# The last stage's three-way sum as TensorE products into PSUM

## The diff under test

GpSimd has no part in the last stage any more. TensorE multiplies x1 and the two contributions of a block with the identity matrix and sums the three products in a PSUM bank of its own for each of the 8 blocks. The product of x1 comes first and is issued for three blocks ahead; the two of the contributions follow when the block's loads are there. VectorE takes the statistics from PSUM, and ScalarE normalises from PSUM; the joining of halves, Ln, Exp, the shift, the output buffers and the stores are as before.

```diff
--- before.py
+++ after.py
@@ -1595,7 +1595,8 @@
             fst = sb6("fst", [P, NTILES, 6])
             fmean, fvar, ftmp, frs, fshift = (sb6(n, [P, NTILES]) for n in ("fmean", "fvar", "ftmp", "frs", "fshift"))
             f_load = [sem(f"f_load{n}") for n in range(NBLK)]
-            f_made, f_x, f_bn, f_join = sem("f_made"), sem("f_x"), sem("f_bn"), sem("f_join")
+            f_x, f_bn, f_join = sem("f_x"), sem("f_bn"), sem("f_join")
+            total = [c6.enter_context(nc.psum_tensor(f"total{n}", [P, TB * D], F32)) for n in range(NBLK)]
             f_rs, f_shift, f_fo = sem("f_rs"), sem("f_shift"), sem("f_fo")
             f_out = [sem(f"f_out{k}") for k in range(4)]
 
@@ -1615,12 +1616,21 @@
                 for k in range(4):
                     sp.wait_ge(f_out[k], 16 * (NBLK // 4))
 
-            @block.gpsimd
-            def _(pool):
+            @block.tensor
+            def _(pe):
+                def add_x1(n):
+                    nc.tensor.matmul(total[n][:], ident[:], y_sb[:, of_block(n), LOG:WIDE], start=True, stop=False)
+
+                for n in range(3):
+                    add_x1(n)
                 for n in range(NBLK):
-                    pool.wait_ge(f_load[n], 16 * TOPK)
-                    nc.gpsimd.tensor_tensor(made[:, 0, of_block(n), :], made[:, 0, of_block(n), :],
-                                            made[:, 1, of_block(n), :], ALU.add).then_inc(f_made, 1)
+                    pe.wait_ge(f_load[n], 16 * TOPK)
+                    for k in range(TOPK):
+                        mm = nc.tensor.matmul(total[n][:], ident[:], made[:, k, of_block(n), :].rearrange("p n d -> p (n d)"),
+                                              start=False, stop=k == TOPK - 1)
+                    mm.then_inc(f_x, 1)
+                    if n + 3 < NBLK:
+                        add_x1(n + 3)
 
             @block.scalar
             def _(act):
@@ -1640,19 +1650,16 @@
                     at_least(act, f_out[n % 4], 16 * (n // 4))
                     for t in range(TB):
                         i = n * TB + t
-                        nc.scalar.activation(fo[:, n % 4, t, :], made[:, 0, i, :], ACT.Identity,
+                        nc.scalar.activation(fo[:, n % 4, t, :], total[n][:, t * D:(t + 1) * D], ACT.Identity,
                                              scale=frs[:, i:i + 1], bias=fshift[:, i:i + 1]).then_inc(f_fo, 1)
 
             @block.vector
             def _(dve):
                 def statistics(n):
                     blk = of_block(n)
-                    dve.wait_ge(f_made, n + 1)
-                    nc.vector.tensor_tensor(made[:, 0, blk, :], made[:, 0, blk, :], y_sb[:, blk, LOG:WIDE],
-                                            ALU.add).then_inc(f_x, 1)
                     dve.wait_ge(f_x, n + 1)
-                    for t in range(n * TB, (n + 1) * TB):
-                        nc.vector.bn_stats(fst[:, t, :], made[:, 0, t, :]).then_inc(f_bn, 1)
+                    for t in range(TB):
+                        nc.vector.bn_stats(fst[:, n * TB + t, :], total[n][:, t * D:(t + 1) * D]).then_inc(f_bn, 1)
                     dve.wait_ge(f_bn, TB * (n + 1))
                     join_halves(dve, fst[:, blk], fmean[:, blk], fvar[:, blk], ftmp[:, blk], f_join, 6 * n)
 
```

## The program it belongs to

```python
def _layernorm(x, axis=-1, eps=1e-05):
    m = jnp.mean(x, axis=axis, keepdims=True)
    v = jnp.var(x, axis=axis, keepdims=True)
    return (x - m) / jnp.sqrt(v + eps)
...
    x = _layernorm(x + _L0_attn_ref(x, ...), axis=-1)                 # x1
    x = _layernorm(x + _L0_ffn_ref(x, L0_ffn_Wr, ...), axis=-1)       # the last stage: x1 + expert outputs
    return x
```

## The kernel as it stood

| what | value |
|---|---|
| time before, median of 3 | 608.31 us (607.51 to 609.6) |
| the profiled execution's own time | 609.49 us |
| its span | 607.4 us |
| busy in the span: PE, DVE, ACT, POOL | 486.5, 371.8, 258.4, 216.2 us |
| last stage, from its first load's issue to the end | 572.84 to 607.4 us |

### Profiler output for the unedited kernel

The page is one execution under the profiler, slowest core; times in us unless marked ns, Lnnn a source line. Parts: engine busy times, 40 slices in busy tenths (PEclk is TensorE's granted clock), DMA queues, the critical chain, the costliest instruction groups (busy, mean ns, idle before and its releaser), DMA issues. The chain is left out here.

```text
span 607.4 us, 12126 instructions
## 1 busy us (share of the span) xinstructions
PE 486.5 (80%) x3968; PEld 430.4 (71%) x3969; DVE 371.8 (61%) x947; ACT 258.4 (43%) x585; POOL 216.2 (36%) x242
## 2 busy tenths in 40 slices
PE   1568999999999999999971029999999999998000
PEld 0558777787778888887751029999999999998000
DVE  5554676777777787787748106555554655555085
ACT  3354555555566656657521013333333233332037
POOL 5427980000003700173747102344442444333160
PEclk9977899999999999999985559999999999999655
DMA  9901660000000100010112285788887788882293
GB/s 285 364 2 75 238 231 13 2 2 1 1 2 15 51 10 2 7 50 20 41 37 90 52 302 164 268 277 271 266 263 248 268 264 264 269 275 77 64 256 104
DMA packets 49770, 83.33 MB, mean 137 GB/s; under 512 B 5392, under 2 KB 34576, under 8 KB 44592
## 3 DMA queue, kind: packets, MB, share of 16 engines
q1 hardware_dynamic: 43152, 69.99, 35.2%
q0 software_dynamic: 4656, 9.75, 4.6%
q10 hardware_dynamic: 1904, 2.89, 1.4%
HBM read 61.29 MB, written 21.31 MB: 136 GB/s over the span
## 5 line engine op out<-in xcount | busy, mean ns | idle before, releaser
L451 POOL DMA_INDIRECT expert_rows<-y_sb,slot_i x64 | 69.8, 1091 | 178.1 <-ACT y_sb L426 159.6
L1580 POOL DMA_INDIRECT made_rows<-yt,to_i x80 | 77.3, 966 | 149.2 <-DVE yt L1554 134.0
L1536 DVE TENSOR_TENSOR hT<-pU,sg 128x512 f32<-128x512 f32 x80 | 55.2, 691 | 73.0 <-PE pU L1456 69.5
L1506 ACT ACTIVATE sg<-pG 128x512 f32<-128x512 f32 x80 | 47.9, 598 | 121.9 <-PE pG L1456 91.3
L1473 PE MATMUL pD<-w_sb,hT 128*128 x640 | 78.2, 275 | 2.9 <-DVE hT L1536 2.9
L1473 PEld LDWEIGHTS pD<-w_sb,hT 128*128 128x128 f32 x640 | 74.6, 192 | 3.3 <-issue 3.3
L1066 DVE TENSOR_TENSOR am<-pAT,causal 128x768 f32<-128x768 f32 x64 | 60.7, 949 | 19.5 <-PE pAT L647 19.4
L667 PE MATMUL pO<-am,vs 128*64 128x256 f32 (+1 forms) x512 | 56.4, 342 | 2.3 <-DVE am L1066 2.3
L1454 PE MATMUL pG<-x_hi,wt 128*128 128x256 f32 x160 | 48.8, 305 | 0.0
L646 PE MATMUL pAT<-qd,kd 64*128 64x256 f32 x256 | 45.7, 431 | 2.9 <-DVE am L1066 1.8
L1456 PE MATMUL pU<-x_hi,wt 128*128 128x256 f32 x160 | 45.5, 285 | 0.0
(11 more groups left out here) (234 smaller groups left out, 1215.9 us busy)
## 6 DMA issues: line engine op xcount, KB each, us to landing
wt<-expert_parts SPq DMA_DIRECT2D x40, 1024.0 KB
xt<-expert_rows SPq DMA_DIRECT2D x40, 133.0 KB
expert_parts<-high SPq DMA_DIRECT2D x16, 256.0 KB, 2.6
expert_parts<-w_lo SPq DMA_DIRECT2D x16, 256.0 KB, 2.4
made<-made_rows SPq DMA_DIRECT2D x16, 256.0 KB, 5.3
x_sb<-in_L_attn_x SPq DMA_DIRECT2D x4, 512.0 KB, 8.2
w_lo<-in_L_ffn_W ACTq DMA_DIRECT2D x1, 2048.0 KB, 14.5
w_lo<-in_L_ffn_W SPq DMA_DIRECT2D x1, 2048.0 KB, 12.4
```

Source lines behind the costliest of these rows:

```text
L451: nc.gpsimd.indirect_dma_start(out=rows_d[:, :], out_offset=bass.IndirectOffsetOnAxis(ap=slot_i[:, k, t:t + 1], axis=0), in_=y_sb[:, t, LO ...
L1506: nc.scalar.activation(sg[:, a], pG[a][:], ACT.Silu).then_inc(t_silu, 1)
L1536: nc.vector.tensor_tensor(hT[:, r % 2, 2 * a:2 * a + 2, :], pU[a][:], sg[:, a], ALU.mult).then_inc(t_hid, 1)
L1580: nc.gpsimd.indirect_dma_start(out=made_d[:, :], out_offset=bass.IndirectOffsetOnAxis(ap=to_i[:, r, n:n + 1], axis=0), in_=yt[:, r, n, :], ...
```

## Forecast, written ahead of the run

VectorE was taken to pace the last stage, then TensorE: 573 + 24 x 0.87 + about 2 = 595.9 for the last product, 3.4 us earlier than 599.29; less some 0.8, 2.6 us won: 605.7 us, range 603.6 to 608.2.

## On the chip

Run time went down by 0.62%.

The kernel takes 606.7 us (601.39 to 609.26, 20 runs) against 609.94 us (605.84 to 614.48, 20 runs) before: a ratio of 0.9938, with a 95% interval of 0.9915 to 0.9961, that is 0.6% or some 3.8 us faster (2.4 to 5.2 by the interval; the two medians alone differ by 3.2). The profiled execution took 607.44 us, its span is 605.7 us. Executions of one kernel lie 8 us apart, and the work ahead of the last stage varies between profiles by more than the change is worth.

A forecast was written before the change was run, and what follows sets the result against it.

The forecast's parts named there:

- That VectorE set the pace: Last stage before the change: VectorE adds x1 (0.68 us a block), takes statistics of four tiles and joins them, setting the pace.
- the old last addition: VectorE's last addition of x1 in the last stage before the change, taken to end at 599.29 us.
- The price of a product: TensorE in the last stage: 512 float32 columns estimated at 0.87 us at full clock, 1.8 us at half.
- The clock: TensorE begins the last stage at 0.50; the rise was put 3 to 5 us after the first x1 product.
- the way to a slower kernel: Clock stays at 0.50 through the last stage: last product at 615, kernel about 623 us; slower by over 0.3%: 0.11.
- the slow start: TensorE at half clock at the start of the last stage, charged about 2 us in the sum.
- TensorE hardly waits for rows: After the clock rise: first rows land at 576.7, later ones about 1.9 us a block, against 2.6 us of products.
- ScalarE's give-back: Last three blocks come every 1.74 us, faster than ScalarE's about 2.1 us each, giving back some 0.8 us.

The follow-up runs named there:

- the warm start: The changed kernel with 12 unused products of 512 columns added on TensorE before the last stage; ratio 0.9926 to the kernel before, stage 30.78 us.

## Looking back

### Why the prediction was right, and which of its terms were not

**The cause of the gain.** Before, VectorE paced the last stage: seven turns from the first block's statistics to the last's took 20.56 us, 2.39 us each plus 3.8 us in which GpSimd's additions held it up. Now TensorE paces it: five turns of 2.58 us and two of 1.72, 16.33 us, and in the 12.2 us of the profile that lie in the middle of it TensorE was never idle. That is 4.2 us less. The first block's statistics begin 1.4 us later (7.32 instead of 5.92 us after the first load's issue), and from the last block's statistics to the end it is 8.09 us instead of 8.08. 4.2 - 1.4 = 2.8 us, which is what the stage lost, 34.56 to 31.74; the timed runs give 0.6% of 609.9, 2.4 to 5.2 us.

**That VectorE set the pace** was right, but the forecast saw only half of why. It names VectorE's own work, the addition of 0.68 us a block among it, and says of GpSimd's addition only that it goes, not that it holds VectorE up. That cost the number nothing, as the forecast starts from where the old last addition ended, delays included. With GpSimd's addition alone left out of the old kernel (the second contribution missing) VectorE's operations of 1.2 us were all back at 0.16 us and the stage took 29.98 us: 4.6 us less, where the whole change gives 2.8. 3.4 of the 4.6 us are shorter turns, 1.3 the addition ahead of the first block's statistics. With VectorE's addition alone left out the stage took 31.08. With GpSimd's additions put back beside the changed kernel, as work that nobody waits for, the long operations came back, and TensorE still did a block every 2.58 us; from the first statistics to the end that kernel took only 0.3 us more than the change, since VectorE now has slack. What the change really buys is VectorE's freedom from GpSimd and from an addition, and it pays for that with TensorE's time: 2.58 us a block is more than the 2.39 that VectorE needed undisturbed.

The delay has a rule: the Trainium skill, "SBUF — State Buffer", section "SBUF: two separate sides", says that VectorE and GpSimd share a pair of ports, held for a whole instruction by whichever starts first, against VectorE operations with two SBUF inputs or in a 2-port mode. The traces agree: operations of 0.15 to 0.17 us with two SBUF inputs, and a tensor_scalar, took up to 1.25 us beside additions of 1.26 us, and two additions of GpSimd that began behind one of VectorE took 1.64 and 1.54 us, while the groups of four statistics kept 0.87 to 0.89 us.

**The price of a product** was right: estimated at 0.87 us for 512 float32 columns at full clock, measured 0.86; 1.8 us at half clock, measured 1.7. The Trainium skill, "FP8 and Floating Point Precision", section "TensorE Precision Notes", gives true FP32 as 4 passes; 4 x 512 columns at 2.4 GHz, one to a cycle, are 0.853 us, an estimate by that page, and the trace agrees.

**The clock** rose some 4 us after the first product, inside the forecast 3 to 5, so the way to a slower kernel (1.2 GHz throughout, 623 us) did not come about. The forecast charged about 2 us for the slow start. Measured, the three early products took 4.68 us at half clock, and 2.83 with TensorE kept at work before the stage: 1.85 us of TensorE's time. But in the change's profile they were done before the first rows came at 5.3 us, so there the slow start cost nothing; with rows at 3.9 us it would cost 4.68 - 3.9, some 0.8 us, as I work it out from these rows. The kernel with the warm start had a stage 1.0 us shorter, and rows 1.4 us earlier as well, so the slow start is worth at most about 1 us. That term was too large.

**"TensorE hardly waits for rows"** was the step that failed. The first rows were taken to land 3.9 us after their issue, as before the change. In the change they came after 5.3 and 5.4 us in two profiles, and TensorE stood idle for 0.58 and 0.30 us. From there 21 products were left: 5.3 + 21 x 0.86 is 23.4, and the last one ended 23.6 us after the stage's start instead of the forecast 22.9. Why they were late is open; a 16 KB instruction packet lay in the first 3 us of the stage in all three profiles with late rows and in none of the five with rows at 3.9 us, but no run moved it alone. The late rows took the place of the 2 us that the forecast had charged to the clock.

**ScalarE's give-back** was put at 0.8 us: the last blocks come faster than ScalarE takes them, so it falls behind. It fell behind by about 0.25. ScalarE takes 1.49 us for four tiles out of PSUM where it took 1.63 out of SBUF, and 1.81 us a block with Ln and Exp instead of the 2.1 of the forecast, so TensorE's 1.72 at the end hardly outruns it. From the last block's statistics to the end it is 8.09 us; with each x1 product issued in its own block's turn, where ScalarE keeps up, it is 7.83. That in the kernel before it was 8.08 too has another reason: the last eight tiles took 3.17 us to normalise out of SBUF and take 2.88 out of PSUM. The forecast left out this saving, and the two cancel.

**The nearness of the number is in part luck.** The forecast had the last product 3.4 us ahead of the old last addition and took 0.8 off. It came 2.8 us ahead, counted from each stage's own start, and nothing went off. So two misses make 2.6 forecast and 2.8 measured. The time itself, 605.7 us forecast and 606.7 measured, started from 608.31 us, the median of three runs; twenty runs put the kernel before at 609.94.

**The x1 products three blocks ahead** carry over half of the gain in the profiles. With each of them issued in its own block's turn, all seven turns were 2.58 us and the stage took 33.31 us, 1.25 less than before the change, a difference that the timed runs do not resolve (ratio 0.9977, 0.9943 to 1.0011).

### What to carry to other kernels

When a small VectorE operation shows a maximum of eight times its median, look for a GpSimd instruction that starts just ahead of it, and count that delay among what a change can win; here leaving out GpSimd's addition shortened the stage by 4.6 us, leaving out VectorE's own by 3.5. A sum moved to TensorE in float32 cost 0.86 us an operand here, for 512 columns at 2.4 GHz, where VectorE's addition of the same size took 0.68 us, and over half of what the change won came from the products done while TensorE would wait, so put the operands that are already there ahead of those that are still to land. Count a stage from its own first instruction when the rest of the kernel varies by more than the change.

### What the runs showed of the hardware that was not expected

- The same loads had their first rows in use 3.9 us after issue in five kernels and 4.7 to 5.4 us after it in three profiles of the changed kernel and of the one with GpSimd's additions beside it, and the late ones went with a 16 KB instruction packet among the first rows. The Trainium skill, "Runtime: NRT & Kernel Launch", section "Instruction fetch mechanics", has the sequencers fetch in blocks of 16 KiB through DMA queues of their own, at a cost mostly hidden; the size agrees with the trace, and here the loads beside it came up to 1.5 us later.
- An operation on 4 elements a lane can cost 1.25 us, as much as the GpSimd addition beside it, and taking work off VectorE can raise that sum: 3.8 us of delay in the kernel before, 5.2 us with VectorE's addition gone.
- Statistics of 128 elements a lane cost the same from PSUM as from SBUF (medians of 281 and 276 ns), and ScalarE's normalising is a little quicker from PSUM (452 against 478 ns).
